# Head mixing with its output passes laid between the next element's tiles, gates turned and read per batch element, and slot places found by rounding

### What does this kernel compute?

```python
attn = jnp.einsum('bhnd,bhmd->bhnm', q, k)                     # 12 heads of 16, N = 288
attn = jnp.einsum('bhnm,hg->bgnm', attn, W_l) + b_l[None, :, None, None]
attn = jax.nn.softmax(attn, axis=-1)
attn = jnp.einsum('bhnm,hg->bgnm', attn, W_w) + b_w[None, :, None, None]
reaction = 3.0 * jnp.einsum('bhnk,bhkm->bhnm', attn - eye, attn) + attn
attn = attn + lamb[None, :, None, None] * reaction
out = jnp.einsum('bhnm,bhmd->bhnd', attn, v)
out = out.transpose(0, 2, 1, 3).reshape(B, N, C)
return out @ W_proj + b_proj
...
# mixture: gate logits of the 4 x 288 tokens, the best 2 (then 1) of 8 experts, weights by softmax
# expert MLP 192 -> 768 -> 192 on the chosen tokens
```

### What does the change do?

The tail of an element is cut into steps, and `TAIL` says behind which tile each one goes; the two output passes run on parts of 100, 100 and 88 query rows, from a ring of four AT parts instead of one AT. The loops over tiles are written out. Scores use three banks instead of four, mixing two instead of four, and u, w and the pair of transpose and projection one each. The projection's bias is added by GpSimd ahead of the stage. In the mixtures, each element's gate matmuls follow the next element's transposes, and its experts are chosen as soon as its logits are there. The slot of a token is found by rounding: a large constant is added and taken away again. The place comparison reads two-byte operands. The addition of the attention's output to h moves from the weights of the experts to between the gates and the count. The convolution's loads are cut into pairs of one weight piece and one patch piece.

```diff
 B = 4
 D = 128
 KC = 16
...
 AHEAD = 3
-LOOPS = (JT - AHEAD) // 4
+NV = B * JT
+RN = 10 * RT
+ROW_PARTS = [(RN * q, min(RN, N - RN * q)) for q in range(NT)]
+TAIL = {14: ("u", 0), 24: ("u", 1), 26: ("z", 0), 27: ("z", 1), JT + 4: ("u", 2), JT + 6: ("z", 2),
+        JT + 8: ("w", 0), JT + 11: ("w", 1), JT + 12: ("p", 0), JT + 15: ("p", 1), JT + 16: ("w", 2),
+        JT + 18: ("p", 2)}
+NV_TAIL = NV + 20
 EX = 8
...
 
-        AT = big[0:CP, 0:NT * H * N].rearrange("p (c h n) -> p c h n", c=NT, h=H)
+        AT = [big[0:CP, NT * H * RN * i:NT * H * RN * (i + 1)].rearrange("p (c h n) -> p c h n", c=NT, h=H)
+              for i in range(4)]
+
...
 
-            pe.wait_ge(ld_conv, 16)
             halves = [claim(("conv", i), "act") for i in range(2)]
             for k in range(KC):
-                if k % 2 == 0:
-                    pe.wait_ge(ld_patch[k // 2], 16)
+                if k in ld_conv:
+                    pe.wait_ge(ld_conv[k], 32)
                 for i in range(2):
                     mm = pe.matmul(halves[i][:, :], convw[:, k, :], patches[:, k, 512 * i:512 * i + 512],
...
-            def project(b, oT, w, r):
-
-                for i in range(NT):
-                    ps = claim(("proj", r, b, i), "dve")
-                    pe.matmul(ps[0:CP, 0:C], ones[0:1, 0:CP], row[0:1, r:r + C], start=True, stop=False)
-                    for g in range(HG):
-                        mm = pe.matmul(ps[0:CP, 0:C], oT[:, g, CP * i:CP * i + CP], w[:, g, :],
-                                       start=False, stop=(g == HG - 1))
-                    done(mm, "dve")
...
+
+            def scores(v):
+                b = v // JT
+                pe.wait_ge(tk_q, v + 1)
+                if v >= 3:
+                    pe.wait_ge(tk_exp, v - 2)
+                for k in range(CK):
+                    r = CP + k
+                    mm = pe.matmul(bank[v % 3][0:MR, 0:N], qg[v % 4][0:r, k, :], kT[0:r, k, N * b:N * b + N],
+                                   start=(k == 0), stop=(k == CK - 1))
+                mm.then_inc(tk_s, 1)
+
+            def mix(v):
+                pe.wait_ge(tk_w, v + 1)
+                if v >= 2:
+                    pe.wait_ge(tk_at, v - 1)
+                for c in range(NT):
+                    mm = pe.matmul(bank[3 + v % 2][0:CP, MR * c:MR * c + MR], pt[v % 4][:, CP * c:CP * c + CP],
+                                   wms[v % 4][:, :], start=True, stop=True)
+                mm.then_inc(tk_mix, 1)
+
+            def over_keys(ps, stationary, b, q):
+                n = ROW_PARTS[q][1]
                 for g in range(HG):
-                    ps = claim(("u", b, g), "act")
                     for c in range(NT):
                         for j in range(4):
-                            mm = pe.matmul(ps[HP * j:HP * j + HP, 0:N], vpad[0:CP, NT * b + c, 4 * g + j, :],
-                                           AT[:, c, 4 * g + j, :], start=(c == 0), stop=(c == NT - 1))
-                    done(mm, "act")
-
-                for i in range(NT):
-                    pe.wait_ge(z_ready, b + 1)
-                    ps = claim(("z", b, i), "act")
-                    for g in range(HG):
-                        mm = pe.transpose(ps[0:CP, 128 * g:128 * g + 128], zT[:, g, CP * i:CP * i + CP],
-                                          ident[:, :])
-                    done(mm, "act")
-
+                            mm = pe.matmul(ps[HP * j:HP * j + HP, RN * g:RN * g + n], stationary(c, 4 * g + j),
+                                           AT[(NT * b + q) % 4][:, c, 4 * g + j, 0:n], start=(c == 0),
+                                           stop=(c == NT - 1))
+                return mm
+
+            def first_outputs(b, q):
+                k = NT * b + q
+                pe.wait_ge(tk_at, JT * b + min(10 * q + 10, JT))
+                if k:
+                    pe.wait_ge(tu_kept, k)
+                over_keys(bank[5], lambda c, h: vpad[0:CP, NT * b + c, h, :], b, q).then_inc(tu_mm, 1)
+
+            def turn_first(b, i):
+                pe.wait_ge(tz_made, NT * b + min(CP * (i + 1) // RN, NT - 1) + 1)
+                if i:
+                    pe.wait_ge(tz_kept, NT * b + i)
+                elif b:
+                    pe.wait_ge(tp_added, NT * b)
                 for g in range(HG):
-                    pe.wait_ge(act_evac, free_at[("z", b, NT - 1)])
-                    ps = claim(("w", b, g), "dve")
-                    for c in range(NT):
-                        for j in range(4):
-                            mm = pe.matmul(ps[HP * j:HP * j + HP, 0:N], znat[:, c, 4 * g + j, :],
-                                           AT[:, c, 4 * g + j, :], start=(c == 0), stop=(c == NT - 1))
-                    done(mm, "dve")
-                pe.wait_ge(dve_evac, free_at[("w", b, HG - 1)])
-                project(b, oT, wproj, R_P0)
-                free_banks()
+                    mm = pe.transpose(bank[7][0:CP, 128 * g:128 * g + 128], zT[:, g, CP * i:CP * i + CP], ident[:, :])
+                mm.then_inc(tz_mm, 1)
+
+            def second_outputs(b, q):
+                k = NT * b + q
+                pe.wait_ge(tz_kept, NT * b + NT)
+                if k:
+                    pe.wait_ge(tw_o, k)
+                over_keys(bank[6], lambda c, h: znat[:, c, h, :], b, q).then_inc(tw_mm, 1)
+
+            def first_projection(b, i):
+                pe.wait_ge(tw_o, NT * b + i + 1)
+                if i:
+                    pe.wait_ge(tp_added, NT * b + i)
+                for g in range(HG):
+                    mm = pe.matmul(bank[7][0:CP, 0:C], oT[:, g, CP * i:CP * i + CP], wproj[:, g, :],
+                                   start=(g == 0), stop=(g == HG - 1))
+                mm.then_inc(tp_mm, 1)
+
+            for v in range(NV_TAIL):
+                if v < NV:
+                    scores(v)
+                if AHEAD <= v < NV + AHEAD:
+                    mix(v - AHEAD)
+                for b, stage, i in tail_of(v):
+                    if stage == "u":
+                        first_outputs(b, i)
+                    elif stage == "z":
+                        turn_first(b, i)
+                    elif stage == "w":
+                        second_outputs(b, i)
+                    else:
+                        first_projection(b, i)
+            pe.wait_ge(tp_added, NT * B)
 
 
...
             def mixture(s, n):
 
-                for b in range(B):
+                def logits(b):
                     pe.wait_ge(act_evac, free_at[("yT", n, b, CK - 1)])
                     ps = claim(("gate", s, b), "dve")
                     for i in range(NT):
@@ -707,6 +741,13 @@
                             mm = pe.matmul(ps[0:CP, EX * i:EX * i + EX], yT96[:, k, CP * t:CP * t + CP],
                                            gate_w[s][:, k, :], start=(k == 0), stop=(k == CK - 1))
                     done(mm, "dve")
+
+                for b in range(B):
+                    pe.wait_ge(ln_y, B * POWER[n] + b + 1)
+                    turn96_of(n, b)
+                    if b:
+                        logits(b - 1)
+                logits(B - 1)
 
                 r = TT * CHOICES[s]
...
-                    act.activation(znat[:, i, :, :], ps[0:CP, 0:H * HP].rearrange("p (h d) -> p h d", h=H),
-                                   ACT.Copy).then_inc(act_evac, 1)
+
+            def softmax(v):
+                act.wait_ge(tk_max, v + 1)
+                if v >= 4:
+                    act.wait_ge(tk_mix, v - 3)
+                act.activation(pt[v % 4][0:MR, :], bank[v % 3][0:MR, 0:N], ACT.Exp, bias=nm[v % 4][0:MR, :],
+                               accum_out=sums[v % 4][0:MR, :]).then_inc(tk_exp, 1)
+
+            def keep(v):
+                b, t = divmod(v, JT)
+                q = min(t // 10, NT - 1)
+                n0 = RT * t - RN * q
+                known = max(0, RT * t - LAST_ROW)
+                act.wait_ge(tk_mix, v + 1)
+                if t % 10 == 0 and NT * b + q >= 4:
+                    act.wait_ge(tw_mm, NT * b + q - 3)
+                act.activation(AT[(NT * b + q) % 4][:, :, :, n0:n0 + RT - known], bank[3 + v % 2][0:CP, 0:NT * MR]
+                               .rearrange("p (c h n) -> p c h n", c=NT, h=H)[:, :, :, known:RT],
+                               ACT.Copy).then_inc(tk_at, 1)
+
+            def keep_first(b, q):
+                k = NT * b + q
+                r0, n = ROW_PARTS[q]
+                act.wait_ge(tu_mm, k + 1)
+                if b:
+                    act.wait_ge(tw_o, k - 2)
+                act.activation(uT[:, :, r0:r0 + n], bank[5][:, 0:HG * RN].rearrange("p (g n) -> p g n", g=HG)[:, :, 0:n],
+                               ACT.Copy).then_inc(tu_kept, 1)
+
+            def keep_turned_first(b, i):
+                act.wait_ge(tz_mm, NT * b + i + 1)
+                if b:
+                    act.wait_ge(tw_mm, NT * b)
+                act.activation(znat[:, i, :, :], bank[7][0:CP, 0:H * HP].rearrange("p (h d) -> p h d", h=H),
```

(160 more changed lines are left out.)

38 lines of the change are left out of this document (14 added, 24 removed).

### Where does the old version spend its time?

The page is one execution under the profiler, slowest core; times in us unless marked ns, Lnnn a source line. Parts: engine busy times, 40 slices in busy tenths (PEclk is TensorE's granted clock), DMA queues, the critical chain, the costliest instruction groups (busy, mean ns, idle before and its releaser), DMA issues.

```text
span 1067.4 us, 19059 instructions
## 1 busy us (share of the span) xinstructions
PE 912.2 (85%) x6156; PEld 725.1 (68%) x6157; DVE 532.2 (50%) x1689; ACT 419.2 (39%) x1132; POOL 253.8 (24%) x387
## 2 busy tenths in 40 slices
PE   5699889879989999899799999746999917974996
PEld 2359658757858668587576666636999915774996
DVE  0386486454525435354446666655333384365333
ACT  0163553414526425255126666302554401411552
POOL 1100100213303123141313333103444310012441
PEclk9998899889999989999899999956999956975997
DMA  9700000020000000000000000093111091051112
GB/s 366 220 1 1 1 0 1 1 89 1 0 1 1 1 1 0 1 0 1 1 1 2 2 1 2 1 244 115 44 44 44 30 211 37 1 189 41 44 42 82
DMA packets 26677, 49.75 MB, mean 47 GB/s; under 512 B 4332, under 2 KB 20444, under 8 KB 25468
## 3 DMA queue, kind: packets, MB, share of 16 engines
q1 hardware_dynamic: 22460, 40.55, 12.8%
q0 software_dynamic: 4160, 8.46, 2.5%
HBM read 41.13 MB, written 7.86 MB: 46 GB/s over the span
## 4 chain that ended last, share of the span: by engine, by line
PE 77%; DVE 16%; issue 2%; DMA 2%; ACT 1%; POOL 0%; SPq 0%; ACTq 0%; DVEq 0%; POOLq 0%
PE bank L571 11%; PE bank L781 8%; PE bank L579 7%; PE bank L633 6%; PE bank L744 5%; PE bank L530 5%; PE bank L643 3%; PE bank L754 3%; PE bank L387 3%; PE bank L537 2%; PE bank L659 2%; PE bank L616 2%; DVE st L1059 2%; PE bank L599 2%; PE bank L447 2%
## 5 line engine op out<-in xcount | busy, mean ns | idle before, releaser
L571 PE MATMUL bank<-low,qg 96*120 96x288 f32 x464 | 130.3, 407 | 2.7 <-DVE h L1190 2.2
L1586 POOL TENSOR_TENSOR rstd<-ve,mhalf 96x3 f32<-96x3 f32 (+1 forms) x44 | 35.6, 808 | 352.3 <-DVE ve L1065 352.3
L1616 POOL TENSOR_TENSOR qg<-low,wlT 96x240 f32<-96x240 f32 x116 | 68.6, 594 | 163.3 <-PE bank L571 138.3
L938 ACT ACTIVATE pt<-bank,nm 120x288 f32<-120x288 f32 x116 | 58.0, 500 | 114.7 <-DVE nm L1219 114.7
L1219 DVE TENSOR_REDUCE nm<-bank 120x1 f32<-120x288 f32 x116 | 53.1, 458 | 83.8 <-PE bank L571 82.8
L579 PEld LDWEIGHTS bank<-wms,pt 121*96 121x96 f32 x696 | 84.0, 163 | 14.9
L571 PEld LDWEIGHTS bank<-low,qg 96*120 96x120 f32 x464 | 77.0, 184 | 19.2 <-DVE h L1190 3.1
L579 PE MATMUL bank<-wms,pt 121*96 121x120 f32 x696 | 88.8, 266 | 0.0
L781 PE MATMUL bank<-low,big 128*128 x504 | 87.5, 329 | 0.7 <-ACT big L1010 0.7
L781 PEld LDWEIGHTS bank<-low,big 128*128 128x128 f32 x504 | 81.6, 190 | 3.7 <-issue 3.7
L633 PE MATMUL bank<-low,qg 96*126 96x288 f32 x224 | 75.8, 421 | 0.9 <-DVE low L1180 0.9
(11 more groups left out here) (234 smaller groups left out, 1642.8 us busy)
## 6 DMA issues: line engine op xcount, KB each, us to landing
low<-in_ew SPq DMA_DIRECT2D x16, 579.0 KB, 7.7
big<-in_patches SPq DMA_DIRECT2D x8, 1024.0 KB, 14.0
big<-in_ew SPq DMA_DIRECT2D x4, 1152.0 KB, 13.9
big<-in_ew SPq DMA_DIRECT2D x4, 768.0 KB, 20.1
tokens<-y SPq DMA_DIRECT2D x3, 864.0 KB, 18.0
z<-results SPq DMA_DIRECT2D x8, 216.0 KB, 3.9
low<-in_qkv_w SPq DMA_DIRECT2D x2, 768.0 KB, 20.9
big<-in_ew SPq DMA_DIRECT2D x4, 384.0 KB, 12.2
```

Of the source, the lines that this page charges most:

```text
L571: mm = pe.matmul(bank[u][0:MR, 0:N], qg[u][0:r, k, :], kT[0:r, k, N * b:N * b + N], start=(k == 0), stop=(k == CK - 1))
L938: act.activation(pt[u][0:MR, :], bank[u][0:MR, 0:N], ACT.Exp, bias=nm[u][0:MR, :], accum_out=sums[u][0:MR, :]).then_inc(tk_exp, 1)
L1616: pool.tensor_tensor(qg[u][0:CP, :, :].rearrange("p k (h n) -> p k h n", h=H), qT[0:CP, :, bass.ds(n0, RT)].unsqueeze(2).to_broadcast([CP, ...
```

### How long did it take before?

| | |
|---|---|
| median of 3 runs | 1070.59 us |
| profiled execution | 1069.26 us, span 1067.4 us |
| TensorE (PE) busy | 912.2 us, 85% of the span |
| VectorE (DVE) busy | 532.2 us, 50% |
| ScalarE (ACT) busy | 419.2 us, 39% |
| GpSimd (POOL) busy | 253.8 us, 24% |
| share of the chain that ended last | PE 77%, DVE 16% |
| convolution, first matmul | at 11.70 us |
| head mixing, first to last tile's tail | 251.6 to about 523 us |
| first routing's comparison, subtraction and count | 0.83, 0.80 and 0.81 us |
| its place comparison, in the timeline | 3.35 us, 96x3072 |
| a group of four loads of 32 columns | 110 ns |

### Faster or slower?

New time over old: 0.9735, so faster.

The changed kernel takes 1041.17 us (median of 4 runs, 1036.96 to 1047.88) against 1070.32 us before in the same comparison, a ratio of 0.9735 with a 95% interval of 0.9682 to 0.9788. The profiled execution has a span of 1039.3 us, against 1067.4. TensorE's busy time fell from 912.2 to 904.8 us and its share of the span rose from 85 to 87%.

The account below looks back on a forecast made before the run. TensorE was taken to bound head mixing, and gates and routing to lie on the chain. Head mixing 6, start 4 and gates with routing 17 us summed to 27 us less, 1043 us, range 1024 to 1066.

Parts of the forecast that it names:

- head mixing: Head mixing stage: tails laid between the next element's tiles and no bias matmuls save 22 us, cutting costs 16; net 6 us less.
- gates with routing: Both mixtures: gate matmuls moved into waits, experts chosen per element, rounding and a faster place compare, together 17 us less.
- The failed step: Output passes in head mixing: weight loads bound each 100-column part at 2.2 us, 53 us against 37, cost 16 us.
- The strongest danger named: Head mixing: narrow tiles' loading and streaming don't overlap, 3.6 us a part, 33 us more, kernel 1076 us; slower overall 0.09.
- The savings there: Head mixing: interleaved tails remove 4, 7 and 4 us, the last tail perhaps 2, bias matmuls 5; together 22 us.
- the last tail: Last element's tail in head mixing: perhaps 2 us removed.
- The bias matmuls: Twelve projection steps in head mixing: without bias matmuls they lose 0.4 us each, 5 us.
- the slow pass: Second element's tail in head mixing: one pass of outputs took 7.93 instead of 4.62 us; 7 us removed there.
- The start: First convolution matmul, waiting until 11.70: smaller load pieces start it some 4 us earlier; 4 us counted in the sum.
- Moving gate matmuls into waits: Gates behind the last element's turn: half the 48 matmuls, three quarters in the second mixture, move into waits; 4 and 5 us.
- The place compare: Routing: the 3.28 us compare may halve in two-byte operands; with rounding 3 us, and 1.5 in the second routing.
- Rounding: Routing: replaces 2.4 us of comparing and counting by 1; with the place compare 3 us, and 1.5 in the second routing.

### Why the time came out as predicted, and which steps were wrong

The prediction was 1043 us, 27 less than before, and 1041.17 was measured, 29 less. The direction held, and so did the reason given for head mixing: idle time goes when an element's tail is laid between the next element's tiles. But that the sum came so close is luck: of its three terms, head mixing was put at 6 us and brought 16.6, and gates with routing were put at 17 and brought about 7.

**The main cause** is head mixing, 16.6 of the 28.1 us by which the span fell: it went from 272.0 to 255.4 us. With the new head mixing alone in the kernel before, the stage took the same 255.4 us and the kernel 1053.77 against 1068.01. Two things in it gain. The steps behind an element's last tile now run between the next element's tiles, where TensorE is never idle: 233.73 us busy in 234.14. By the windows before and after, this removed 11.9 us of idle time and the 3.3 us of one pass at half clock. And TensorE no longer adds the bias, some 8 us. Smaller losses, told below, give back about 7. These shares are estimates from the traces, and add up to 16.2. That the placement is needed is shown: with the ring, the parts and GpSimd's bias kept, but the late part of each tail in one piece again, the stage took 281.7 us and the kernel 1067.45. So is the bias: with it as a matmul again, the stage took 268.4 us and the kernel 1053.19, though some 5 of those 13 us are a clock that fell in the last tail of that execution.

**Head mixing: predicted 6 us, measured 16.6.** The failed step said that the weight loads bound a part of 100 columns, since the loads of a pass were busy 2.2 us: 53 us for 24 parts instead of 37. A part took 1.68 us at 100 columns and 1.50 at 88, and a whole pass 4.62 at 288: 0.23 ns for each column and matmul in a part, 0.22 in a whole pass. The 24 parts take 16 x 1.68 + 8 x 1.50 = 38.9 us against 37.0, so cutting cost 2 us and not 16. The loads' busy time was no floor: behind the last element the loads of three parts are busy for 4.5 us together, 1.5 a part, though each load is still recorded with 110 ns. Seventy-two records of 110 ns are 7.9 us and fit into 1.68, so the loads overlap each other and the matmuls. (The 110 ns is the record of one load; the prediction took it for a group of four.) The strongest danger named, loads and matmuls one behind the other at 3.6 us a part, didn't occur at full clock.

The savings there were put at 22 us. With the bias at 8 instead of 5 they would be 25, and 23 after the cutting; 16.6 came. Two losses that the sum lacked are 7.1 us together, somewhat more than this gap of 6.4. Behind each part that breaks the run of tiles, the four score matmuls take 1.16 instead of 0.97 us, 20 times, 3.8 us. And the last tail, which has no tiles to hide between, was to lose 2 us of idle time; behind the last tile TensorE's idle time rose by 1.3 instead, as the waits between the steps there add up to 4.4 us instead of 3.3.

**The bias matmuls: predicted 5 us, measured about 8.** Put back as a matmul in the twelve projections, with GpSimd's addition removed, it cost 0.66 us in each of the nine that lie between tiles, not 0.4. GpSimd's addition stands ahead of the stage and holds back no matmul.

**The clock was missing from the argument.** The prediction read the slow pass of the second element's tail (7.93 instead of 4.62 us) as a loss of the tail and never said why. With the late tails in one piece, granted clock fell to 0.81, 0.81 and 0.67 in the three, and the same 100-column part took 3.23 us instead of 1.68. In them pauses of 0.6 to 1.0 us had stood between short bursts of TensorE. That cost 11 us beside 14 us of idle time. By the Trainium skill, "TensorE: Matmul & The Clock Gate", section "Part 1: The HAM clock gate", the clock is full or half according to how busy TensorE has been; the trace agrees, in head mixing, with full clock over the whole 234 us of tiles and half clock only in or behind the pauses of tails.

**The start: predicted 4 us, measured 4.4 in the trace and 4.7 with the loads changed alone.** The first matmul was to come some 4 us earlier and came 6.4 earlier, and the convolution ended 6.8 earlier. From there to head mixing the traces of eight kernels, which differ there only in GpSimd's addition of the bias and one small operation of VectorE, took between 210.2 and 214.9 us, so a difference of 2 us between two traces there has no cause that these runs can show. That 4 us came out is in part luck.

**Gates and routing: predicted 17 us, measured about 7.** With this part alone the kernel took 1062.00 us against 1068.95. Four steps failed by their size:

- Moving gate matmuls into waits was to bring 4 and 5 us and brought 1.6 and 2.2. In the first mixture VectorE hands over the third and fourth element 1.1 us apart, so only one element's gates are done by then, and three elements' gates, at 1.8 to 2.0 us each at the low clock (0.50), still follow. The addition to h that was moved there, 1.35 us on VectorE, ends half a microsecond behind the last gate matmul and costs that much on the chain.
- The place compare was to halve in two-byte operands, worth 1.6 us and half of that in the second routing. It took 3.28 us, as before. One of its operands repeats one element; an added compare of 1280 elements took 1.48 us with such an operand and 0.82 with rows in both. The Trainium skill, "Vector Engine (DVE) Microarchitecture Reference", section 5.1, says that a two-source operation with two-byte operands that read one element 16 times ran at one result a cycle; this case's trace agrees for 128 times, in that such an operand takes 1.8 times as long as a row.
- Rounding brought 1.3 us in the first routing, about as put, and 0.4 in the second, where the compare and the count that it replaces are shorter.
- The earlier routing released the first gather of tokens into the expert weights' load. Its rows were there for TensorE 4.8 us after its issue instead of 2.9, which held back 1.4 us; with this part alone, 6.0 us, and 2.6 held back. The prediction asked what stood on the chain and not what the earlier chain would meet.

Choosing the experts per element hid 1.9 and 1.8 us, as predicted (2 each).

The three parts alone brought 14.2, 4.7 and 7.0 us, together 25.9, and the whole change 29.2; its own four times lie 11 us apart, so whether the parts help each other isn't shown.

### What carries over to other kernels?

When a stage runs one engine without a gap and has a serial tail of short dependent steps behind each round, lay the tail between the next round's tiles even if that cuts its matmuls into narrower ones: matmuls in 32-column tiles of the array cost by their moving columns down to 88 here, plus about 0.2 us each time they break a run of full-width matmuls. Count what the pauses of a serial tail cost in granted clock as well as in idle time. Before a chain in front of a load is shortened, look at what the DMA engines still carry at its end, and before an operand is narrowed for speed, look at whether it repeats one element.

### What did the runs show of the hardware?

- 72 matmuls of 88 columns with their 72 weight loads of 32 columns took 1.50 us, 20.8 ns for each pair, at full clock.
- A tail with pauses doesn't always cost clock: of the four tails of the kernel before only the second had a slow pass. The last element's tail ran its matmuls at full clock in the changed kernel; with the bias put back it had a part of 3.23 us, and the clock had fallen ahead of the first bias matmul. Such a fall cost 3 to 5 us.
- A gather of 128 rows was there for TensorE 2.9 to 3.1 us after its issue on quiet DMA engines (busy share 0.12 to 0.14), and after 4.2 to 6.0 us beside a load of expert weights (0.73 to 0.80).
- While GpSimd added a row to 96x2304 elements (5.11 us), an operation of VectorE on 128x3 elements took 5.04 us; without that addition it took 0.16.
